# Attention on one core: six of eight weight chunks transposed through DRAM, the value product 15 steps behind

## The diff under test

Chunks 0 and 4 of each tile are turned on TensorE; the six others are bounced. The write to DRAM stays 8 steps behind the scores; the read-back comes 11 steps behind (three after the write) into one of two raw buffers; the split comes 13 steps behind and the value product 15. Three part buffers serve both kinds of chunk by a fixed table. The DRAM scratch has 6 chunks for 4. The last tile is still turned on TensorE in full.

```diff
@@ -748,17 +748,18 @@
 
     H, XT, M, ident, q = keep["X"], x1T_view(keep), keep["M"], keep["ident"], keep["Q"]
     SLOTS = 16
+    TURNED = (0, 4)
+    HOME, HOME_AHEAD = (0, 0, 1, 2, 1, 1, 0, 2), (7, 3, -2, 4, 7, 3, -2, 4)
+    PER_TILE = NC - len(TURNED)
     BODY = 16
     LAST = NT * NC
     LATE = LAST - NC
-    TURNS = LATE // 2
+    TURNS, BOUNCES = LATE // NC * len(TURNED), LATE // NC * PER_TILE
     PAIRS = LAST // 2
-    PPB = BODY // 2
     Q = 4
     B = P // Q
-    Z = 4
-    BY_PE, BY_DMA = 0, 1
-    PE_AV, DMA_FLIP, DMA_PARTS, DMA_AV = 10, 8, 12, 14
+    Z = 6
+    PE_AV, DMA_FLIP, DMA_BACK, DMA_PARTS, DMA_AV = 10, 8, 11, 13, 15
 
     with ExitStack() as ctx:
         def sb(name, shape, dt):
...
@@ -773,9 +774,8 @@
         adj = sb("adj", [P, SLOTS, CH], F32)
         pm = sb("pm", [P, NC + 1, CH], F32)
         bias = sb("bias", [P, 2, CH], BF16)
-        turned = sb("turned", [P, 2, CH], F32R)
-        flip = sb("flip_parts", [P, 2, 2, CH], F32R)
-        flip_raw = sb("flip_raw", [P, CH], F32)
+        parts = sb("weight_parts", [P, 3, 2, CH], F32R)
+        flip_raw = sb("flip_raw", [P, 2, CH], F32)
         mx, sums = sb("mx", [P, 2, NC], F32), sb("sums", [P, 2, NC], F32)
         mrow, nmax = sb("mrow", [P, 2, 1], F32), sb("nmax", [P, 2, 1], F32)
         rsum, rinv = sb("rsum", [P, 2, 1], F32), sb("rinv", [P, 2, 1], F32)
@@ -792,7 +792,7 @@
         x1_in = [sem("x1_in0"), sem("x1_in1")]
         out_sent = [sem("out_sent0"), sem("out_sent1")]
         z_out = [sem(f"z_out{i}") for i in range(Z)]
-        z_back = sem("z_back")
+        z_back = [sem("z_back0"), sem("z_back1")]
         q_done, q_hi, q_lo = sem("q_done"), sem("q_hi"), sem("q_lo")
         adj_ready, bias_ready = sem("adj_ready"), sem("bias_ready")
         scores_done, masked, mrow_ready, nmax_ready = (sem(n) for n in
...
@@ -829,9 +829,27 @@
 
             return LATE + i, (LATE + i) % BODY
 
+        def home(s, back):
+
+            return parts[:, HOME[(s - back) % NC], :, :]
+
+        def home_free(eng, k, s, back):
+
+            ahead = back + HOME_AHEAD[(s - back) % NC]
+            if not is_static(k) or BODY * k + s - ahead >= 0:
+                if of_pe(s, ahead):
+                    eng.wait_ge(pe_av_done, nth_turn(k, s, ahead) + 1)
+                else:
+                    eng.wait_ge(dma_av_done, nth_bounce(k, s, ahead) + 1)
+
         def late_parts(i):
 
-            return turned if i % 2 == 0 else flip[:, 1, :, :]
+            return parts[:, 0, :, :] if i % 2 else q[:, :, :, :].rearrange("p f h n -> p (f h n)")\
+                .rearrange("p (h n) -> p h n", h=2)
+
+        def last_home(i):
+
+            return parts[:, 2 if (BOUNCES - i) % 2 == 0 else 1, :, :]
 
         def late_bank(i):
 
...
@@ -883,43 +907,52 @@
                 sp.dma_start(out[ds(n, 1), :, :].rearrange("o p n -> (o p) n"), rows[:, s, :])\
                     .then_inc(out_sent[s], 16)
 
-            def bounce_out(k, j):
-
-                i = PPB * k + j
+            def bounce_out(k, s):
+
+                i = nth_bounce(k, s, DMA_FLIP)
+                at = nth_bounce(0, s, DMA_FLIP) % Z
                 sp.wait_ge(flipped, i + 1)
-                sp.dma_start(z_dram[j % Z, :, :], adj[:, 2 * j + 1, :]).then_inc(z_out[j % Z], 16)
-
...
-
-                i = PPB * k + j
-                if not is_static(k) or i >= 1:
-                    sp.wait_ge(flipped_lo, i)
-                sp.wait_ge(z_out[j % Z], 16 * (PPB // Z * k + j // Z + 1))
+                sp.dma_start(z_dram[at, :, :], adj[:, (s - DMA_FLIP) % BODY, :]).then_inc(z_out[at], 16)
+
+            def written(k, s, back):
+
+                at = nth_bounce(0, s, back)
+                sp.wait_ge(z_out[at % Z], 16 * (2 * PER_TILE // Z * k + at // Z) + 16)
+
+            def bounce_in(k, s):
+
+                i, at = nth_bounce(k, s, DMA_BACK), nth_bounce(0, s, DMA_BACK)
+                if not is_static(k) or i >= 2:
+                    sp.wait_ge(flipped_lo, i - 1)
+                written(k, s, DMA_BACK)
                 for b in range(Q):
-                    if turnover and b == Q - 1:
-                        sp.wait_ge(out_sent[j // 4], 16 * k)
-                    sp.dma_start(flip_raw[b * B:(b + 1) * B, :].rearrange("k (a e) -> k a e", a=Q),
-                                 z_dram[j % Z, :, :].rearrange("(a k) (b e) -> b k a e", a=Q, b=Q)[b])\
-                        .then_inc(z_back, 16)
-
-            def eight(k, chunks=PPB):
-                for j in range(chunks):
-                    i = PPB * k + j
-                    later = not is_static(k) or k >= 1
-                    bounce_out(k, j)
-                    if not is_static(k) or 1 <= i < PAIRS - PPB + 1:
-                        sp.wait_ge(weighted, 2 * i)
-                        adj_load(i + PPB - 1, (j - 1) % PPB)
-                    bounce_in(k, j, later and j in (2, 6))
-                    if later and j in (2, 6):
-                        x1_load(2 * k + j // 4, j // 4)
-                    if later and j in (1, 5):
-                        store(2 * k - 2 + j // 4, j // 4)
-
-            eight(0)
-            with sp.Fori(1, NT // 2 - 1) as k:
-                eight(k)
-            eight(NT // 2 - 1, PPB // 2)
+                    sp.dma_start(flip_raw[b * B:(b + 1) * B, at % 2, :].rearrange("k (a e) -> k a e", a=Q),
+                                 z_dram[at % Z, :, :].rearrange("(a k) (b e) -> b k a e", a=Q, b=Q)[b])\
+                        .then_inc(z_back[at % 2], 16)
+
+            def step(k, s):
+                u = s // NC
+                if not of_pe(s, DMA_BACK) and live(k, s, DMA_BACK):
+                    bounce_in(k, s)
+                if (s - DMA_BACK) % 2 == 0 and live(k, s, DMA_BACK):
+                    w = NC * k + (s - DMA_BACK) // 2
+                    if not is_static(k) or w + NC < PAIRS:
+                        sp.wait_ge(weighted, 2 * w + 2)
+                        for back in (DMA_BACK, DMA_BACK - 1):
+                            if not of_pe(s, back):
+                                written(k, s, back)
+                        adj_load(w + NC, (s - DMA_BACK) // 2 % NC)
+                if not of_pe(s, DMA_FLIP) and live(k, s, DMA_FLIP):
+                    bounce_out(k, s)
+                if s % NC == 3 and of_tile(k, s, 3):
+                    store(2 * k + u - 3, 1 - u)
+                if s % NC == 5 and of_tile(k, s, 3):
+                    sp.wait_ge(out_sent[1 - u], 16 * (k - 1 + u))
+                    x1_load(2 * k + u - 1, 1 - u)
+
+            walk(sp, step)
+            for s in range(3):
+                bounce_in(NT // 2, s)
             store(NT - 3, 1)
             sp.wait_ge(out_sent[1], 16 * (NT // 2 - 1))
             x1_load(NT - 1, 1)
...
@@ -1020,16 +1055,14 @@
                         act.wait_ge(nmax_ready, 2 * k + (s - 8) // NC + 1)
                     exponential(a)
                 if of_pe(s, 9) and live(k, s, 9):
-                    e = nth(k, s, 9)
+                    e = nth_turn(k, s, 9)
                     act.wait_ge(turn_done, e + 1)
-                    if not is_static(k) or e >= 1:
-                        act.wait_ge(pe_av_done, e)
-                    nc.scalar.activation(turned[:, HI, :], turnP[:, :], ACT.Copy).then_inc(turned_hi, 1)
+                    home_free(act, k, s, 9)
+                    nc.scalar.activation(home(s, 9)[:, HI, :], turnP[:, :], ACT.Copy).then_inc(turned_hi, 1)
                 if not of_pe(s, DMA_PARTS) and live(k, s, DMA_PARTS):
-                    i = nth(k, s, DMA_PARTS)
-                    if not is_static(k) or i >= 2:
-                        act.wait_ge(dma_av_done, i - 1)
-                    bounced_high(i, (s - DMA_PARTS) // 2 % 2)
+                    at = nth_bounce(0, s, DMA_PARTS)
+                    home_free(act, k, s, DMA_PARTS)
+                    bounced_high(PER_TILE * k + at // 2, at % 2, home(s, DMA_PARTS))
 
             def exponential(a):
 
...
                 nc.scalar.activation(pm[:, slot(a), :], pm[:, slot(a), :], ACT.Exp, bias=nmax[:, u, :],
                                      accum_out=sums[:, u, c:c + 1]).then_inc(exp_done, 1)
 
-            def bounced_high(i, b):
-
-                act.wait_ge(z_back, 16 * Q * (i + 1))
-                nc.scalar.activation(by_run(flip[:, b, HI, :]), raw_runs(), ACT.Copy).then_inc(flipped_hi, 1)
+            def bounced_high(turn, b, part):
+
+                act.wait_ge(z_back[b], 16 * Q * (turn + 1))
+                nc.scalar.activation(by_run(part[:, HI, :]), raw_runs(b), ACT.Copy).then_inc(flipped_hi, 1)
 
             def late_high(i):
...
@@ -1112,10 +1152,10 @@
                 turning(k, s)
                 if s % NC == 0 and of_tile(k, s, 2):
                     row_sums(2 * k + s // NC - 2, s // NC)
-                if s % NC == 6 and of_tile(k, s, 2):
+                if s % NC == 7 and of_tile(k, s, 2):
                     n, r = 2 * k + s // NC - 2, s // NC
```

(116 more changed lines are left out.)

## What the kernel has to compute

```python
h = x @ W                                   # 4096 x 256
scores = h @ U @ h.T                        # 4096 x 4096
att = softmax(where(S > 0, scores, -inf))   # S = adj + eye
y = (S * att * mask) @ h
out = layernorm(x + y)
```

## The kernel as it stood

| what | value |
|---|---|
| time, median of 3 | 1660.65 us (1660.54 to 1660.82) |
| the profiled execution | 1663.18 us, span 1661.3 us |
| TensorE busy | 1636.6 us (99%) |
| VectorE, ScalarE, GpSimd busy | 1028.1, 731.9, 543.7 us (62%, 44%, 33%) |
| granted TensorE clock | 0.998 |
| HBM traffic | 263.98 MB read, 52.43 MB written |

### Its profile

The page is one execution under the profiler, slowest core; times in us unless marked ns, Lnnn a source line. Parts: engine busy times, 40 slices in busy tenths (PEclk is TensorE's granted clock), DMA queues, the critical chain, the costliest instruction groups (busy, mean ns, idle before and its releaser), DMA issues. The chain is left out here.

```text
span 1661.3 us, 28118 instructions
## 1 busy us (share of the span) xinstructions
PE 1636.6 (99%) x8288; PEld 1373.5 (83%) x8288; DVE 1028.1 (62%) x2483; ACT 731.9 (44%) x1439; POOL 543.7 (33%) x479
## 2 busy tenths in 40 slices
PE   8999999999999999999989999999999999999997
PEld 6888888888888888888878888888888888888876
DVE  5655454555566656666566766666766666766665
ACT  5554444454444444444324444444444444444443
POOL 0000000000000000000026666666666666666663
PEclk9999999999999999999999999999999999999999
DMA  7655555565656665666854555555555555555551
GB/s 286 222 198 189 187 190 177 191 201 190 204 187 222 207 211 179 222 213 218 299 189 156 176 183 178 178 175 182 185 175 178 180 175 181 185 175 178 180 174 56
DMA packets 173199, 317.06 MB, mean 191 GB/s; under 512 B 19040, under 2 KB 98912, under 8 KB 172256
## 3 DMA queue, kind: packets, MB, share of 16 engines
q1 hardware_dynamic: 166384, 300.75, 55.5%
q10 hardware_dynamic: 6768, 15.73, 2.5%
HBM read 263.98 MB, written 52.43 MB: 190 GB/s over the span
## 5 line engine op out<-in xcount | busy, mean ns | idle before, releaser
L436 DVE TENSOR_TENSOR adj_parts<-adj_raw,adj_parts 128x512 fp32r<-128x512 f32 x512 | 350.0, 692 | 315.6 <-ACT adj_parts L297 314.9
L297 ACT ACTIVATE adj_parts<-adj_raw 128x512 fp32r<-128x512 f32 x512 | 320.7, 631 | 393.2 <-PE aggP L574 389.9
L952 POOL TENSOR_TENSOR pm<-pm,adj 128x512 f32<-128x512 f32 x252 | 335.1, 1347 | 62.8 <-ACT pm L1037 58.2
L285 POOL TENSOR_TENSOR rstd<-veps,neg_half 128x1 f32<-128x1 f32 x32 | 18.0, 564 | 817.0 <-DVE veps L524 817.0
L1130 DVE CUSTOM_DVE_ANT_0 pm<-scoreP,bias 128x512 f32<-128x512 f32 x256 | 176.4, 689 | 165.8 <-PE scoreP L1238 165.5
L1027 ACT ACTIVATE turned<-turn_att 128x512 fp32r<-128x512 f32 x124 | 74.4, 600 | 377.4 <-PE turn_att L1279 377.4
L957 POOL TENSOR_TENSOR flip_parts<-flip_raw,flip_parts 128x512 fp32r<-128x512 f32 x124 | 162.3, 1309 | 205.7 <-ACT flip_parts L1043 201.1
L1037 ACT ACTIVATE pm<-pm,nmax 128x512 f32<-128x512 f32 x256 | 182.2, 715 | 85.0 <-DVE nmax L1139 85.0
L572 PE MATMUL aggP<-adj_parts,node_x 128*128 128x512 f32 x512 | 201.6, 394 | 7.8 <-DVE adj_parts L436 7.8
L1236 PE MATMUL scoreP<-node_h,q 128*128 128x512 f32 x512 | 202.5, 395 | 1.7 <-PEq L69 1.7
L572 PE MATMUL aggP<-adj_parts,node_h 128*128 128x512 f32 x512 | 202.2, 395 | 0.0
(11 more groups left out here) (176 smaller groups left out, 2645.2 us busy)
## 6 DMA issues: line engine op xcount, KB each, us to landing
adj_raw<-adjT SPq DMA_DIRECT2D x256, 512.0 KB, 3.4
adj<-adjN SPq DMA_DIRECT2D x128, 512.0 KB, 4.0
zd<-adj SPq DMA_DIRECT2D x124, 256.0 KB, 2.2
flip_raw<-zd SPq DMA_DIRECT2D x496, 64.0 KB, 2.0
x1T<-src_parts ACTq DMA_DIRECT2D x7, 1024.0 KB, 8.3
node_h<-x1T SPq DMA_DIRECT2D x14, 512.0 KB, 6.7
src_raw<-xT SPq DMA_DIRECT2D x8, 512.0 KB, 4.7
h1T<-outT ACTq DMA_DIRECT2D x8, 512.0 KB, 3.6
```

Source lines behind the costliest of these rows:

```text
L297: return nc.scalar.activation(out, value, ACT.Copy)
L436: return nc.vector.tensor_tensor(out, value, high.bitcast(F32), ALU.subtract)
L952: return nc.gpsimd.tensor_tensor(pm[:, slot(a), :], pm[:, slot(a), :], adj[:, a, :], ALU.mult)
```

## A guess before measuring

TensorE was taken to set the pace, its matmuls alone forming the chain of waits. The sum was 1660.65 - 28.5 (62 chunks no longer turned) + 1.2 = 1633.4 us, with a range from 1630 to 1648.

## Measured

Run time stayed within half a per cent, up by 0.36%.

| | before | after |
|---|---|---|
| time, median of 6 runs | 1660.74 us | 1667.83 us (1664.41 to 1669.6) |
| profiled span | 1661.3 us | 1662.2 us |
| TensorE, VectorE, GpSimd busy | 1636.6, 1028.1, 543.7 us | 1613.3, 1150.7, 628.0 us |

The ratio is 1.0036, with an interval of [1.0026, 1.0047]: slower by 0.4%, where 1.6% faster was forecast. TensorE is busy for 23 us less, and yet the end comes later.

What follows compares the result with a forecast made beforehand.

Steps and rivals of the forecast that it cites:

- what TensorE saves: On TensorE, two of four turned chunks leave each of 31 tiles: 62 x 0.46 = 28.5 us removed.
- transfers, read-back buffers, SyncE's queue and GpSimd's own time suffice: Per tile of about 24 us: GpSimd 18.7 plus about 1, SyncE 13 plus some 2, buffers 17 us; transfers' share about 0.75.
- VectorE and ScalarE trade one operation for one of the same length: In the tiles changed, each of these two engines swaps one operation for an equally long one.
- no wait of TensorE in the steady state: In the steady state, added work fits a tile's new time of about 24 us, so TensorE never waits.
- the forecast named 1 us and added 1.2: Tail, TensorE busy 22.6 of 32 us: four remainders among GpSimd's last weightings add 1 us; the sum has 1.2.
- The other side: GpSimd at 82% and SyncE's in-order queue deliver bounced parts over 0.9 us late per tile: about 1670 us; slower 0.07.

## Review

### Why the prediction was wrong: VectorE's operations wait for GpSimd's

**Right: what TensorE saves.** The forecast took 0.46 us for the four transposes of a chunk, times 62 chunks, 28.5 us. With VectorE's waits for GpSimd taken out of the changed kernel (the mask bias replaced by a transpose of 0.44 us) it took 1632.4 us, against 1633.4 us forecast. From one row maximum to the next but one, on average from the 4th tile to the 32nd, it was 49.92 us before and 48.05 us there, 1.87 us less; 4 x 0.46 is 1.84.

**Right: transfers, read-back buffers, SyncE's queue and GpSimd's own time suffice.** In that same run the share of the transfers was 0.77, GpSimd was busy 78%, ScalarE waited 85.3 us of 500 for returned chunks, and TensorE was still busy 499.25 of 500 us.

**Wrong: "VectorE and ScalarE trade one operation for one of the same length", and so no wait of TensorE in the steady state.** The traded operations are indeed alike (0.68 and 0.70 us). But VectorE also makes a mask bias for each chunk, a tensor_scalar of 0.42 us, and if that starts while GpSimd works, it waits until GpSimd's operation ends. It went from 535 to 937 ns on average, over 256 chunks 103 us. From 1000 to 1500 us VectorE rose from 340.70 to 423.10 us busy. The forecast tested GpSimd for its own capacity and never for what it does to VectorE. The hint was in the page before: the bias's mean of 535 ns, when most took 0.42.

**The main cause.** VectorE is late because its mask bias waits for GpSimd, and that eats the saving: TensorE stands still about 1.0 us in each tile (about 21 us from 1000 to 1500 us, by the distances of its starts beyond the ordinary ones, against about 2 us before), ahead of the transposes and the value product of turned chunks. Two tiles took 50.15 us, of 49.92 before. Two runs pin it down: the bias without the wait gave 1632.4 us, and an equally unblocked bias made nearly as long as the blocked one gave 1659.8 us. The same replacement in the kernel before changed nothing (1661.3 us).

The profiled executions show where the time goes. TensorE started its last score matmul at 1625.2 us in the changed kernel and at 1594.8 us with the bias replaced, so 30.4 us were lost up to there, for 28.5 saved. From that matmul to the end it was 35.0 us before and 37.0 us after, 2.0 us more, where the forecast named 1 us and added 1.2. The sum, 1660.7 - 28.5 + 30.4 + 2.0, is 1664.6 us. The profiled execution took 1664.4 us; it was the shortest of six, and no profile shows what made the others longer, up to the median of 1667.8.

**Why the bias got longer** is a matter of phase more than of GpSimd's load. Where it became longer in the kernel before, it had started a median 0.92 us into a GpSimd operation of 1.3 us, and waited little; in the changed kernel it was 0.16 us. Two more GpSimd operations a tile in the kernel before left that meeting at 0.93 us and the bias at 550 ns. What the bias meets in the changed kernel is mostly GpSimd's remainders, the operations that make the low parts of bounced chunks: 64 of the 107 longer ones from 1000 to 1500 us, and none of 62 before. The traces suggest how this comes about: while VectorE does a chunk's transpose (0.70) and masking (0.69), GpSimd finishes a weighting or remainder (1.3) and starts its next operation just ahead of the bias. That is read from the timeline and was not isolated.

**What made it reach TensorE.** The change also moved two row additions (0.92 us) to just ahead of the masking that the tile's maximum waits for. With them behind that masking the changed kernel took 1652.5 us, 15.4 us less. They cost this only together with the long bias: with the bias replaced and the additions left where they are, the time was the 1632.4 us. The prediction did not look at that move at all.

**The other side.** As the way to a slower kernel the forecast named GpSimd and SyncE bringing bounced parts late, with about 1670 us. That the size was near is luck; the mechanism was another: the parts that came late were those of turned chunks, and neither the transfers nor SyncE made them late.

The Trainium skill's "SBUF — State Buffer", section "Who interferes with whom", adds that a VectorE instruction with at most one SBUF input outside the two-port modes does not contend. The trace agrees: VectorE's transposes took 0.70 us in both kernels, and its masking 0.69.

### What to carry to other kernels

When a change puts more work on GpSimd, look for VectorE's tensor_scalar operations on SBUF: compare their mean with their shortest, and count up to one whole GpSimd operation for each one that may start behind it. An engine at 68% with room on paper can still be the one that sets the pace, when its operations wait inside their own busy time: such a wait showed here as a longer operation and not as idle time. And look at what stands just ahead of the operation that a whole tile waits for. It can matter more than the sum of an engine's work: with the two row additions moved, VectorE was busy 453.8 us of 500 instead of 423.1, and the kernel was 15.4 us faster.

### What was new of the hardware

- A blocked tensor_scalar ended a median 0.28 us behind GpSimd's operation, though it takes 0.42 us by itself; up to 1.56 us in all.
- It works the other way too: a GpSimd weighting that started while the bias ran took up to 1.54 us instead of 1.30 (1132.96 us in the changed kernel: 1.49).
- Two added GpSimd operations a tile (1.23 us each) on a buffer of their own, none of which met a mask bias, made the kernel before slower by 6.8 us, although GpSimd went only from 336.68 to 369.69 of 500 us busy.
